# Mixture-of-experts pages of two 64-row units: gate and up transposed, staged weights, and weights applied in the last sums

### Which function is being tuned?

```python
x = x + attn(layernorm(x), ctx_768)                     # x: (16, 256, 128), ctx: (16, 64, 96)
t = layernorm(x).reshape(-1, 128)                       # 4096 tokens
scores = sigmoid(t @ gate_w.T) + gate_bias              # 64 experts in 8 groups
# the best 4 groups by their largest score are kept, then the 6 largest scores of these
topk_w = topk_w / (topk_w.sum(-1, keepdims=True) + 1e-8)
h = silu(einsum('th,eih->eti', t, eg_w)) * einsum('th,eih->eti', t, eu_w)    # eg_w, eu_w: (64, 64, 128)
routed = einsum('eti,ehi,te->th', h, ed_w, comb)                             # ed_w: (64, 128, 64)
shared = silu(t @ sg_w.T) * (t @ su_w.T) @ sd_w.T
out = x + shared + routed
```

### What was edited?

A page keeps 128 rows but consists of two units of 64 rows, and each unit has an expert of its own, so that there are 224 pages (56 quads) in place of 256 (64). Gate and up are computed transposed: the expert's weights are TensorE's stationary operand and a unit's 64 columns move, so that h needs no transpose. h is laid out with zeros, 128 x 128 a page, and multiplied by the down weights of both units at once, stacked on 128 partitions. For this VectorE copies the weights of the lower units of a quad to a fixed place, and ScalarE those of the upper units. The routing weight is no longer applied to each page's result by ScalarE, but in the last sums by VectorE. The weights and the context are passed in the layout that the kernel uses, and their transposes in the kernel are gone. Five parts are prefilled ahead in place of seven, with other numbers of pages needed ahead of the scatters, and in bodies 1 to 4 the engines take their work in another order. A sequence can now open up to four units of an expert, so the placing has two more comparisons.

```diff
-PAGES = E + B * TOK * TOPK // P
+U = P // 2
+MOST_OPENED = TOK // U
+HALVES = P // U
+PAGES = (E + B * TOK * TOPK // U) // HALVES
 NQ = PAGES // QUAD
-CODE, EXPERT, WEIGHT = D, D + 1, D + 2
-PC = D + 3
+CODE, EXPERT = D, D + 1
+PC = D + 2
 FILL = B * TOK * TOPK // P // B
 FIRST_FILL = PAGES % FILL
 FILLS = PAGES // FILL
-FILLS_AHEAD = 1 + (E - FIRST_FILL) // FILL + 1
-FIRST_SUM = E // QUAD + 2 * FILL // QUAD + 2
+FILLS_AHEAD = 1 + (E // HALVES - FIRST_FILL) // FILL + 1
+FIRST_SUM = E // HALVES // QUAD + 2 * FILL // QUAD + 3
...
-UPFRONT = 7
+CTX_PIECES = ((0, 1), (1, 2), (2, 6), (6, 16))
+UPFRONT = 5
...
-        w_d = sb("w_d", [INTER, E, D])
-        sg_t = sb("sg_t", [D, P])
-        su_t = sb("su_t", [D, P])
+        w_d = sb("w_d", [HALVES * INTER, E, D])
+        sgu_t = sb("sgu_t", [D, 2 * P])
+        sg_t, su_t = sgu_t[:, 0:P], sgu_t[:, P:2 * P]
...
-        s_act = sb("s_act", [P, QUAD, INTER])
-        h_s = [sb(f"h_s{j}", [P, QUAD, INTER]) for j in range(2)]
-        h_t = [sb(f"h_t{j}", [INTER, QUAD, P]) for j in range(2)]
+        s_act = sb("s_act", [INTER, QUAD, HALVES, U])
+        h_t = [sb(f"h_t{j}", [HALVES * INTER, QUAD, HALVES, U]) for j in range(2)]
+        gu_now = [sb(f"gu_now{i}", [P, QUAD, HALVES, 2 * INTER]) for i in range(2)]
+        d_now = [sb(f"d_now{i}", [HALVES * INTER, QUAD, D]) for i in range(3)]
+        y_ps = (bank_o, bank_q)
...
+            def load_experts(w):
+                part = slice(4 * w, 4 * w + 4)
+                sp.dma_start(w_gu[:, part, :], expert_gu[:, part, :]).then_inc(experts_in, 16)
+                for h in range(HALVES):
+                    sp.dma_start(w_d[h * INTER:(h + 1) * INTER, part, :], expert_d[:, part, :]).then_inc(experts_in, 16)
...
-                sp.wait_ge(wd_done, w + 1)
-                load_raw(w)
+                sp.wait_ge(xn2_ready, TPB * (w + 1))
+                load_experts(w)
...
-                if n == 0:
+                if 0 <= n < 2:
                     scatter(n, 1)
                 if any_norm(b + 1):
                     inverse_deviations(b + 1)
-                if n > 0:
+                if on(n) and n >= 2:
...
-            def gate_up_weights(w):
-                act.wait_ge(wgu_done, w + 2)
-                copy(w_gu[:, bass.ds(4 * w, 4), :].rearrange("p e (u i) -> p u e i", u=2),
-                     bank_w[:, :].rearrange("p (u e i) -> p u e i", u=2, e=4)).then_inc(wgu_ready, 1)
-
-            def down_weights(w):
-                act.wait_ge(wd_done, w + 2)
-                for a in range(2):
-                    copy(w_d[:, bass.ds(4 * w, 4), :].rearrange("p (j a) h -> p j a h", a=2)[:, :, a, :],
-                         bank_w[a * INTER:(a + 1) * INTER, 0:2 * P].rearrange("p (j h) -> p j h", j=2)).then_inc(wd_ready, 1)
...
+                if filling(b):
+                    if on(b - 3):
+                        copy_ranks(b - 3)
+                    if on(b - 2):
+                        normalise_x2(b - 2, side)
                     transposed_x(b + 2)
-                if on(b - 1):
+                    if on(b - 2):
+                        transposed_x2(b - 2)
                     copy_raw(b - 1)
-                if on(b - 3):
-                    copy_ranks(b - 3)
-                if on(b - 2):
-                    normalise_x2(b - 2, side)
-                if on(b):
+                    if on(b - 2):
+                        half_tanh(b - 2)
                     transposed_max(b)
-                if on(b - 2):
-                    transposed_x2(b - 2)
-                if on(b):
+                    transposed_o(b - 1)
                     exps(b)
-                if on(b - 2):
-                    half_tanh(b - 2)
-                if on(b + 2):
                     evacuate_qk(b + 2)
...
+            def page_result(q):
+                j = q % SLOTS
+                act.wait_ge(y_done, q + 1)
+                if q >= SLOTS:
+                    act.wait_ge(y_out[j], 16 * QUAD * (q // SLOTS))
+                copy(y_s[j][:, :, :], y_ps[q % 2][:, :].rearrange("p (g h) -> p g h", g=QUAD)).then_inc(y_ready, 1)
+
+            def fetch_upper(q):
+
+                act.wait_ge(packed, q + 1)
+                v = nc.values_load(expert_i[q % SLOTS][U:U + 1, 0:1], engines=(mybir.EngineType.Activation,), min_val=0,
+                                   max_val=E ** QUAD - 1,
+                                   skip_runtime_bounds_check_because="it packs four results of max_index over E experts")
+                e = [(v // E ** g) % E for g in range(QUAD)]
+                if q >= 2:
+                    act.wait_ge(gu_done, q - 1)
+                if q >= 3:
+                    act.wait_ge(y_done, q - 2)
                 for g in range(QUAD):
+                    copy(gu_now[q % 2][:, g, 1, :], w_gu[:, bass.ds(e[g], 1), :].rearrange("p e i -> p (e i)"))
+                for g in range(QUAD):
+                    copied = copy(d_now[q % 3][INTER:2 * INTER, g, :],
+                                  w_d[INTER:2 * INTER, bass.ds(e[g], 1), :].rearrange("p e h -> p (e h)"))
+                copied.then_inc(upper_ready, 1)
+
+            def quad(q):
+                act.wait_ge(gu_done, q + 1)
+                if q > 0:
+                    act.wait_ge(h_ready, HALVES * q)
+                act.activation(s_act[:, :, :, :].rearrange("p g h t -> p (g h t)"), gu_ps[q % 2][0:INTER, :], ACT.Silu).then_inc(act_ready, 1)
+                if q + 1 < NQ:
+                    page_x(q + 1)
+                if q == 0:
+                    fetch_upper(1)
+                    page_result(0)
+                elif q > 1:
+                    page_result(q - 1)
+                if q + 2 < NQ:
+                    fetch_upper(q + 2)
...
-                chained("opens", dve.scalar_tensor_tensor(out=opens[:, :], in0=filled_to[:, :], scalar=2.0 * P, in1=full[:, :],
-                                                          op0=ALU.is_gt, op1=ALU.add))
-                chained("weight", dve.tensor_copy(pay[:, :, :, WEIGHT], weight[:, :, :]))
-                after("opens")
+                more = full
+                for m in range(2, MOST_OPENED + 1):
+                    chained(("opens", m), dve.scalar_tensor_tensor(out=opens[:, :], in0=filled_to[:, :], scalar=float(m * U),
+                                                                   in1=more[:, :], op0=ALU.is_gt, op1=ALU.add))
+                    more = opens
+                    after(("opens", m))
...
+            def places_first(b):
+
+                shifts(b)
+                if on(b - 3):
+                    find_rows(b - 3)
+                    for t in range(TPB):
+                        pick_rows(b - 3, t)
+                        places_to_int(b - 3, t)
+                both_maxima(b)
+                sum_inverse(b - 1)
+                divide_by_sum(b - 1)
...
+            def fetch_lower(q):
+
+                dve.wait_ge(packed, q + 1)
+                v = nc.values_load(expert_i[q % SLOTS][0:1, 0:1], engines=(mybir.EngineType.DVE,), min_val=0,
+                                   max_val=E ** QUAD - 1,
+                                   skip_runtime_bounds_check_because="it packs four results of max_index over E experts")
+                e = [(v // E ** g) % E for g in range(QUAD)]
+                if q >= 2:
+                    dve.wait_ge(gu_done, q - 1)
+                if q >= 3:
+                    dve.wait_ge(y_done, q - 2)
+                for g in range(QUAD):
+                    dve.tensor_copy(gu_now[q % 2][:, g, 0, :], w_gu[:, bass.ds(e[g], 1), :].rearrange("p e i -> p (e i)"))
+                for g in range(QUAD):
+                    copied = dve.tensor_copy(d_now[q % 3][0:INTER, g, :],
+                                             w_d[0:INTER, bass.ds(e[g], 1), :].rearrange("p e h -> p (e h)"))
+                copied.then_inc(lower_ready, 1)
...
             def combine(b, t):
 
                 n = TPB * b + t
                 dve.wait_ge(ys_in[b % YS_SLOTS], 16 * (b // YS_SLOTS + 1))
-                if n > 0:
-                    dve.wait_ge(summed, n)
-                dve.tensor_reduce(routed[:, t, :], ys[b % YS_SLOTS][:, t, :, :].rearrange("p k h -> p h k"), AX.X,
-                                  ALU.add).then_inc(added, 1)
-                dve.wait_ge(added, n + 1)
                 dve.wait_ge(sh_added, b + 1)
                 xt = xb[:, n, :]
-                dve.tensor_tensor(xt, routed[:, t, :], xt, ALU.add).then_inc(summed, 1)
+                for k in range(TOPK):
+                    if k > 0:
+                        dve.wait_ge(added, (TOPK - 1) * n + k)
+                    part = dve.scalar_tensor_tensor(out=xt, in0=ys[b % YS_SLOTS][:, t, k, :], scalar=weight[:, n, k:k + 1], in1=xt,
+                                                    op0=ALU.mult, op1=ALU.add)
+                    part.then_inc(added if k < TOPK - 1 else summed, 1)
...
+            def take_codes(q):
+                j = q % SLOTS
```

(205 more changed lines are left out.)

231 lines of the change are left out of this document (73 added, 158 removed).

### What did one profiled run look like?

The page is one execution under the profiler, slowest core; times in us unless marked ns, Lnnn a source line. Parts: engine busy times, 40 slices in busy tenths (PEclk is TensorE's granted clock), DMA queues, the critical chain, the costliest instruction groups (busy, mean ns, idle before and its releaser), DMA issues.

```text
span 685.4 us, 11587 instructions
## 1 busy us (share of the span) xinstructions
PE 487.6 (71%) x3208; PEld 380.1 (55%) x3208; DVE 394.0 (57%) x1925; ACT 322.2 (47%) x854; POOL 457.7 (67%) x493
## 2 busy tenths in 40 slices
PE   3877487778777877349688768777776888878720
PEld 2655265556555645239576646656665776767520
DVE  4238578878888796685234233345654554664552
ACT  3558366767666664242145344333433344444320
POOL 3001657777777777777167777777777777777772
PEclk9999779978998796559779788888878676786875
DMA  7822333333333343221333233345654555564522
GB/s 172 279 97 75 114 107 119 122 122 119 121 122 121 122 159 137 92 74 56 95 75 76 64 74 77 99 145 160 204 153 154 152 177 153 166 180 137 159 72 61
DMA packets 85262, 85.03 MB, mean 124 GB/s; under 512 B 21926, under 2 KB 72114, under 8 KB 85200
## 3 DMA queue, kind: packets, MB, share of 16 engines
q1 hardware_dynamic: 69744, 58.49, 28.9%
q0 software_dynamic: 14336, 25.52, 11.1%
q10 hardware_dynamic: 1120, 0.28, 0.2%
HBM read 39.49 MB, written 48.92 MB: 129 GB/s over the span
## 4 chain that ended last, share of the span: by engine, by line
PE 27%; POOL 24%; issue 22%; DMA 10%; DVE 8%; ACT 7%; SPq 1%; POOLq 1%; DVEq 0%; ACTq 0%
POOL pages L409 14%; POOL results L435 9%; PE bank_s L1015 8%; DMA results<-y_s,codes 6%; PE bank_o L1015 6%; PE bank_s L1086 3%; PE bank_q L1011 2%; PE bank_s L1091 2%; PE bank_q L1015 2%; PE bank_s L1011 2%; POOL rstd L399 1%; DMA y_s<-in_ctx 1%; DVE h_t L973 1%; ACT xn L508 1%; ACT y_s L603 1%
## 5 line engine op out<-in xcount | busy, mean ns | idle before, releaser
L435 POOL DMA_INDIRECT results<-y_s,codes x256 | 250.4, 978 | 93.8 <-issue 69.2
L409 POOL DMA_INDIRECT pages<-payload,place_i x96 | 92.9, 967 | 34.4 <-issue 26.7
L409 POOL DMA_INDIRECT pages<-pg,place_i x96 | 92.8, 967 | 33.2 <-issue 26.8
L603 ACT ACTIVATE y_s<-bank_o,scales 128x128 f32<-128x128 f32 x256 | 73.0, 368 | 80.3 <-PE bank_o L1015 80.3
L1015 PE MATMUL bank_o<-w_d,h_t 64*128 x512 | 89.0, 324 | 17.5 <-DVE h_t L973 17.5
L1015 PE MATMUL bank_s<-w_gu,pxt 128*128 x512 | 98.4, 351 | 3.6 <-ACT pxt L455 0.8
L1015 PEld LDWEIGHTS bank_o<-w_d,h_t 64*128 64x128 f32 x512 | 75.7, 224 | 31.7 <-issue 31.6
L1015 PEld LDWEIGHTS bank_s<-w_gu,pxt 128*128 128x128 f32 x512 | 84.1, 248 | 16.4 <-issue 15.8
L973 DVE COPY h_t<-bank_q 64x256 f32<-64x256 f32 x128 | 53.9, 421 | 47.9 <-PE bank_q L1011 47.0
L959 DVE TENSOR_TENSOR h_s<-bank_s,s_act 128x256 f32<-128x256 f32 x64 | 27.2, 425 | 86.2 <-ACT s_act L613 85.6
L1011 PE MATMUL bank_q<-ident,h_s 128*128 128x128 f32 x128 | 32.0, 337 | 52.4 <-DVE expert_i L935 52.3
(11 more groups left out here) (176 smaller groups left out, 938.3 us busy)
## 6 DMA issues: line engine op xcount, KB each, us to landing
pg<-pages SPq DMA_DIRECT2D x64, 262.0 KB, 3.0
pages<-empty SPq DMA_DIRECT2D x21, 786.0 KB
p_t<-results SPq DMA_DIRECT2D x8, 768.0 KB, 4.8
empty<-results SPq DMA_DIRECT2D x8, 768.0 KB
results<-y_s,codes POOLq DMA_INDIRECT x256
raw_w<-in_L_ffn_eg_w SPq DMA_DIRECT2D x16, 128.0 KB
raw_w<-in_L_ffn_eu_w SPq DMA_DIRECT2D x16, 128.0 KB
raw_w<-in_L_ffn_ed_w SPq DMA_DIRECT2D x16, 128.0 KB
```

The source lines that it names most:

```text
L409: pool.indirect_dma_start(out=pages[:, :], out_offset=bass.IndirectOffsetOnAxis(ap=place_i[n % 2][t][:, k:k + 1], axis=0), in_=payload[n % ...
L435: pool.indirect_dma_start(out=results[:, :], out_offset=bass.IndirectOffsetOnAxis(ap=codes[j][:, g:g + 1], axis=0), in_=y_s[j][:, g, :], i ...
L603: scaled = act.activation(y_s[j][:, g, :], bank_o[:, g * D:(g + 1) * D], ACT.Identity, scale=scales[j][:, g:g + 1])
```

### How long did it take before?

| | |
|---|---|
| median of 3 runs | 683.12 us |
| the profiled execution | 687.18 us |
| its span | 685.4 us |
| PE busy | 487.6 us (71%) |
| PE weight loads busy | 380.1 us (55%) |
| VectorE (DVE) busy | 394.0 us (57%) |
| ScalarE (ACT) busy | 322.2 us (47%) |
| GpSimd (POOL) busy | 457.7 us (67%) |
| busy from 60 to 380 us: PE, DVE, ACT, POOL | 235.3, 223.0, 175.4, 225.2 us |
| busy from 380 to 680 us: PE, DVE, ACT, POOL | 212.3, 142.0, 115.1, 224.0 us |
| mean granted TensorE clock in these two | 0.80, 0.77 |

### What was predicted before the run?

GpSimd's indirect stores were taken to set the pace of the page stage, with three engines close behind. From 683 us, minus 26 (page stage), minus 12 (filling), plus 3 (staging first weights) gave 648 us, range 625 to 676.

### What happened to the run time?

Faster: a run takes 3.5% less time than it did.

After the change the kernel takes 661.05 us (median of 4 runs, 659.08 to 661.95) against 682.8 us (680.75 to 690.93) before: a ratio of 0.965, with a 95% interval of 0.960 to 0.970. That is 22 us by the medians.

What follows compares the result with a forecast made beforehand.

Steps and rivals of the forecast that it cites:

- The main cause: Page stage: GpSimd's indirect stores set the pace; 32 fewer at 1.28 us save 41 us if GpSimd stays the bound.
- Other engines close behind GpSimd: Page stage: TensorE 5.0, VectorE about 5, ScalarE 4.2 us a quad; with waits about 5.4 us, so a gain of 26 us.
- The filling of the first stage: Attention stage: 7 stores lost between 80 and 100 us are 9 us; about 12 us gained with the shorter prefill.
- the transposes and copies taken from TensorE and ScalarE: Attention stage: losing weight transposes and their copies gains nothing from 100 us on, as GpSimd's stores are already dense.
- What is given back at the start of the page stage: Ahead of the first quad: staging the first weights costs 3 us.
- The way to the other side: Page stage: weight fetches make a VectorE or ScalarE quad 6.5 us, the kernel about 705 us; slower by over 2%: 0.09.

### Why was the prediction right, and where one of its steps missed?

Forecast were 648 us, in a range of 625 to 676, and faster by over 2% with a chance of 0.77. Measured are 661 us, a gain of 22 us where 35 were forecast. The direction and the main cause held; two terms of the sum were too hopeful and one too cautious. These errors have opposite signs, and that the number lies as near as 13 us is in part luck: with the page stage at the 26 us that were forecast for it, in place of 34.6, the kernel would have taken about 670 us.

**The main cause: fewer stores at an unchanged pace.** The forecast took GpSimd's indirect stores, one a page, as what holds the page stage, and 32 fewer at 1.28 us as 41 us. That is what happened. The pace between 440 and 640 us stayed at 1.29 us a store, and when the changed kernel was given 256 pages again, it took 702.8 us, 1.022 times the kernel before: the count alone is worth about 39 us, and everything else in the change together costs some 15 us.

**Other engines close behind GpSimd: too cautious.** The forecast took TensorE at 5.0, VectorE at about 5 and ScalarE at 4.2 us a quad, and charged their mutual waits with 15 of the 41 us, which left a gain of 26. From 440 to 560 us, in which 93 / 4 = 23.25 quads are stored, TensorE was busy 96.69 / 23.25 = 4.2 us a quad, VectorE 91.16 / 23.25 = 3.9 and ScalarE 81.26 / 23.25 = 3.5 us. VectorE's weight copies cost 24.6 / 136 = 0.18 us each for the down weights, not up to 0.29; a step of the last sums cost more, 29.4 / 84 = 0.35 us. With one of four stores left out, the stage ran at 4.15 us a quad and the kernel at 598 us, so the other engines have at least about 1 us a quad to spare. The page stage therefore gained more than forecast, 34.6 us from first to last store.

**The filling of the first stage: the step that missed.** The forecast counted 12 us there, on the reasoning that the nine stores between 80 and 100 us could become the sixteen of the next 20 us, once the order of work was changed and the prefill shorter. The last store to the pages came 4.5 us later than before the change (332.9 against 328.4 us). The hole between stores was not closed but moved: the new order sent six more stores ahead of the power that the next sequence's normalisation waits for, and GpSimd then had 6.3 us without a place to store to. The third sequence's first store thus came at 106.6 us, against 106.2 before the change: the filling gave nothing. With the old order of work put back in the changed kernel, that hole was 0.3 us, and the kernel took 657.7 us, no slower than with the new order.

The other 4 us are lost after the filling. There the forecast had it right that the transposes and copies taken from TensorE and ScalarE give nothing, as GpSimd's stores to pages went out every 1.26 to 1.27 us before and after (160 to 280 us). It did not see that they could cost something: GpSimd now waits for VectorE's variances, of which it computes that power, 3.6 us in all from the third sequence on, against nothing before. The longest of these waits, 2.5 us at 231 us, ends a stretch from 214 to 230 us in which TensorE had a granted clock of 0.50, and VectorE waited 3.1 us for it. From 160 to 280 us the clock was 0.68 in place of 0.83, and the same 128 matmul records of the product with v took 13.5 us in place of 8.6.

**What is given back at the start of the page stage: right in kind, too small.** The forecast gave 3 us for staging the first weights. Measured are 2.9 us more until the first store, and another 5.1 us of idle time ahead of the second quad's first store (6.7 against 1.6 us). Of this second part 4.6 us are TensorE's clock. TensorE waited 3.6 us for the first page, as before the change, and then, newly, 2.7 us for the staged weights, and was granted 0.50 of full speed (1.2 of 2.4 GHz) from 338 to 358 us, where the kernel before had 0.69 in the first half of it and 0.83 in the second. With matmuls of no use in these waits the clock was 1.00, the idle time 2.1 us and the stage 4.3 us shorter. The Trainium skill, page "TensorE: Matmul & The Clock Gate", section "What's actually happening", has half rate as the default state and activity as what lifts it. This case's traces agree: the same 16 matmul records took 3.65 us after the waits and 1.97 us where the waits were filled. It is not the whole of it in these traces, as the clock also stayed at 0.50 from 214 to 230 us, where the profile has TensorE busy for 14.6 of 16 us.

The sum as measured in the traces: +4.5 (first stage), +2.9 (to the first store), -41.0 (32 stores), +5.1 (the hole ahead of the second quad), +1.3 (other waits in the page stage), +1.0 (end) = -26.2 us.

**The way to the other side** was that the fetches, with their register loads and dynamic addresses, make a quad 6.5 us long. It did not come. (Its time was also added up wrong: a stage of 364 in place of 328 us, with the forecast's other terms, gives 683 + 36 - 12 + 3 = 710 us and not 705.) ScalarE's eight copies take 0.9 us for each four back to back, and no trace shows ScalarE or VectorE held up by the register work for long. A second danger on this side would have been VectorE's copies holding up GpSimd. The Trainium skill, page "SBUF — State Buffer", section "SBUF: two separate sides", warns that float32 copies of VectorE from SBUF to SBUF keep GpSimd from writing the descriptors of its DMAs. Here VectorE makes eight such copies a quad, and a store took 0.986 us on average against 0.978 before, at most 1.10 against 1.03 us: if the effect is there, it is under 0.01 us a store on average. With three stores a quad and VectorE 89% busy, the longest took 1.44 us.

What stays open: why TensorE's granted clock is lower in the first stage since the change. It was 0.65 to 0.75 from 160 to 280 us in all five traces with the new pages, with the new order of the filling and with the old, against 0.83. In the changed kernel TensorE had fewer matmuls there, 678 records against 731, as the weight transposes were gone, but no run put them back. Four traces with the new order ended the stores to the pages anywhere from 330.6 to 337.2 us, so how much later they end is not known well either.

### What carries over to other kernels?

Where one engine issues at a fixed price per operation, count the operations: smaller groups of rows packed two to a page cut 256 stores to 224, and this paid for eight weight copies a quad on each of two engines. With them a store still went out every 1.29 us, against 1.28 before, as the engines that make them otherwise stood waiting; they cost time at the start of the stage, where the first ones had to be ready. How much room the other engines have is better measured, by taking one operation of the holding engine away, than charged from their busy times. When reordering a filling pipeline, look at what the moved work delays: a 1 us operation behind six stores cost the next sequence its start. And look at the granted clock where a stage begins and where work was taken from TensorE: here it stood at 0.50 for 20 us where a wait for staged weights had come in, and at 0.68 in place of 0.83 in a stage that had lost its weight transposes.

### What did the runs show of the hardware?

The granted clock differed with how long TensorE had to wait, in the middle of the work too. Between 440 and 560 us it was 0.80 with GpSimd holding the pace and 0.93 with one store in four left out. In these 120 us TensorE did 649 matmul records in 96.7 us of busy time in the first case and 803 in 101.9 us in the second. Its busy share of 81% beside the slower engine thus held some time at the lower clock, and it had more in reserve than that share tells.

An indirect store of a page of 128 rows of 512 bytes cost GpSimd 0.98 us and one of 128 rows of 520 bytes (524 before the change) to the pages 0.96 us, with 0.30 us between most of them, in both kernels and in both stages. With three stores a quad two gaps were longer with nothing that the profile shows to wait for (0.62 and 0.87 us).
